# Dispatch of a two-level mixture of experts: layout of the routing rows, one division for two softmaxes, new engine orders

**Trace summary.** One profiled execution on the slowest core, in us unless ns is written; L12 is line 12 of the kernel. 1 busy time (PEld: TensorE's weight loads), 2 busy tenths in 40 slices (PEclk: granted clock), 3 DMA queues, 4 the chain that ended last, 5 costly groups with the idle time before them and its releaser, 6 DMA issues. The chain is left out here.

```text
span 2993.7 us, 65139 instructions
## 1 busy us (share of the span) xinstructions
PE 2821.6 (94%) x22995; PEld 2707.9 (90%) x22995; DVE 1886.5 (63%) x3187; ACT 1459.0 (49%) x3733; POOL 1499.3 (50%) x1500
## 2 busy tenths in 40 slices
PE   5999999999999999999999947886999999999996
PEld 4999999999999999999999937776999999999993
DVE  3566566656656666665666537776777777777764
ACT  4555555455555545555554424443555455445540
POOL 4344443544444354444435434442676767777660
PEclk8999999999999999999999958998999999999999
DMA  4001010110101011010101033454666666666899
GB/s 146 19 27 47 26 47 25 38 36 26 47 26 47 25 37 36 26 47 26 47 25 37 26 116 108 138 136 131 190 206 209 213 211 205 208 213 207 254 311 342
DMA packets 276744, 320.80 MB, mean 107 GB/s; under 512 B 17304, under 2 KB 275608, under 8 KB 276504
## 3 DMA queue, kind: packets, MB, share of 16 engines
q1 hardware_dynamic: 267320, 307.17, 32.8%
q10 hardware_dynamic: 9344, 12.59, 1.1%
HBM read 260.97 MB, written 58.72 MB: 107 GB/s over the span
## 5 line engine op out<-in xcount | busy, mean ns | idle before, releaser
L1707 PE MATMUL u_bank<-x_in,x_w 128*128 128x256 f32 x4608 | 574.2, 283 | 0.0
L1707 PEld LDWEIGHTS u_bank<-x_in,x_w 128*128 128x128 f32 x4608 | 569.2, 192 | 0.1
L1069 POOL TENSOR_TENSOR hT_lo<-h_tmp,hT_hi 128x512 fp32r<-128x512 f32 x192 | 251.9, 1312 | 432.3 <-DVE hT_hi L918 431.1
L1870 POOL TENSOR_TENSOR x_aT<-x_act,x_aT 128x512 fp32r<-128x512 f32 x128 | 299.4, 2339 | 179.5 <-ACT x_aT L1776 179.5
L400 PE MATMUL m_bank<-yT_hi,w_hi 128*128 128x256 f32 x1152 | 340.9, 296 | 0.7
L400 PE MATMUL m_bank<-yT_lo,w_hi 128*128 128x256 f32 x1152 | 322.6, 280 | 0.0
L400 PE MATMUL m_bank<-yT_hi,w_lo 128*128 128x256 f32 x1152 | 322.5, 280 | 0.0
L1866 POOL TENSOR_TENSOR x_w<-expert_raw,x_w 128x768 fp32r<-128x768 f32 x128 | 274.2, 2142 | 95.6 <-DVE x_w L1808 95.6
L1767 ACT ACTIVATE x_gelu<-u_bank,x_b1T 128x256 f32<-128x256 f32 x256 | 121.3, 474 | 405.2 <-PE u_bank L1707 405.2
L1800 DVE TENSOR_TENSOR x_w<-expert_raw,x_w 128x1536 fp32r<-128x1536 f32 x128 | 225.8, 1764 | 102.4 <-ACT x_w L1750 102.4
L1719 PE MATMUL o_bank<-x_w,x_aT 128*128 128x384 f32 x1536 | 287.9, 335 | 1.8 <-POOL x_aT L1870 1.8
(11 more groups left out here) (216 smaller groups left out, 6785.4 us busy)
## 6 DMA issues: line engine op xcount, KB each, us to landing
expert_raw<-in_L_ffn_w_dram SPq DMA_DIRECT2D x384, 384.0 KB, 4.8
ws_raw<-in_L_ffn_w_slot_dram SPq DMA_DIRECT2D x32, 576.0 KB, 7.3
x_in<-in_x_dram SPq DMA_DIRECT2D x32, 384.0 KB
x_res<-in_x_dram SPq DMA_DIRECT2D x32, 384.0 KB, 4.0
residual<-f_sb SPq DMA_DIRECT2D x32, 384.0 KB, 2.5
yn<-yn_sb SPq DMA_DIRECT2D x32, 384.0 KB, 2.5
expert_out<-x_o SPq DMA_DIRECT2D x64, 192.0 KB, 3.0
slots2T<-residual SPq DMA_DIRECT2D x8, 1536.0 KB, 11.8
```

The lines of the kernel that those rows point to most:

```text
L1069: nc.gpsimd.tensor_tensor(hT[i % 3][1][:], h_tmp[i % 2][:], hT[i % 3][0][:].bitcast(F32), ALU.subtract).then_inc(hl.sem, 1)
L1707: mm = pe.matmul(u_bank[n % BANKS][:, g, :], w1s[i % 2][a][:, c, g, c2 * P:(c2 + 1) * P], xT[e % 2][b][:, c, :], start=c == 0 and j == 0, ...
L1870: nc.gpsimd.tensor_tensor(aTs[i % 2][1][:], aT[i % 2][:], aTs[i % 2][0][:].bitcast(F32), ALU.subtract).then_inc(al.sem, 1)
```

**Old kernel.**

- median of 3 runs: 2998.19 us (2991.62 to 3000.15)
- the profiled execution: 2995.9 us, span 2993.7 us
- TensorE busy: 2821.6 us, 94%
- VectorE busy: 1886.5 us, 63%
- ScalarE busy: 1459.0 us, 49%
- GpSimd busy: 1499.3 us, 50%
- first and last logit matmul: 1812.0 and 2075.6 us of the span

**Reference program.**

```python
means = yn.reshape(b, G, E1, m, ns, d).mean(axis=4)
se2 = jnp.einsum('bGkmd,kdf->bGkmf', means, w_slot2)
se2 = se2.reshape(b, G, E1, m, E2, d).transpose(0, 1, 2, 4, 3, 5)
se2 = _l2norm(se2) * scale
logits2 = jnp.einsum('bGksd,bGkemd->bGksem', yn, se2)
disp2 = jax.nn.softmax(logits2, axis=3)                             # over the slots s
comb2 = jax.nn.softmax(logits2.reshape(b, G, E1, S1, E2 * m), -1)   # over the 16 (e, m)
slots2 = jnp.einsum('bGksd,bGksem->bGkemd', yn, disp2)
```

**Modification.** Five edits, all in `dispatch`. (1) `seT` is laid out with the inner expert ahead of the graph, so the copy that fills it writes contiguous runs, and the logit matmuls read it through a strided view in the old order of elements. (2) Both planes of `lg` are multiplied by their reciprocals in one VectorE instruction, in place, instead of one for the dispatch plane and four for the combine blocks. (3) ScalarE copies the four combine blocks from `lg` to `comb` (`comb_blocks`). (4) The transposes of the dispatch weights become a function of their own, `disp_T`, and `exps` waits until those of the group before have read `lg`. (5) The orders of TensorE, ScalarE, VectorE and GpSimd are changed.

```diff
--- before.py
+++ after.py
@@ -1162,7 +1162,7 @@
     yn = [yn0, sb(ctx, "d_yn1", [P, NJ, D])[:],
           slots2T[:, E1 - 1].rearrange("p c b s -> p (c b s)").rearrange("p (j d) -> p j d", d=D)]
     ynT = [ynT0, sb(ctx, "d_ynT1", [P, DC, NJ, P])]
-    seT = sb(ctx, "d_seT", [P, DC, NB, M2, E2])
+    seT = sb(ctx, "d_seT", [P, DC, E2, NB, M2])
     se = [sb(ctx, f"d_se{i}", [P, D]) for i in range(2)]
     msum = sb(ctx, "m_sum", [P, DC, NB * M2 // HB])
     mT = [[sb(ctx, f"mT_{i}_{s}", [P, DC, P], F32R) for s in range(2)] for i in range(HB)]
@@ -1194,8 +1194,8 @@
     wh, wl = S("ws_hi", E2), S("ws_lo", 2 * E2)
     g_full, sq, ve, rs, se_ok, s_full, seT_ok = (S(n, NV) for n in (
         "se_full", "se_ss", "se_ve", "se_rs", "se_ok", "se_T", "seT"))
-    l_full, lmT_ok, mx_ok, sub_ok, ex_ok, sm_ok, rc_ok, disp_ok, c_full, ct_ok = (S(n, HB) for n in (
-        "d_l_full", "d_lmT", "d_max", "d_less_max", "d_exp", "d_sum", "d_recip", "d_disp", "d_c_full", "d_ct"))
+    l_full, lmT_ok, mx_ok, sub_ok, ex_ok, sm_ok, rc_ok, nm_ok, c_full, ct_ok = (S(n, HB) for n in (
+        "d_l_full", "d_lmT", "d_max", "d_less_max", "d_exp", "d_sum", "d_recip", "d_norm", "d_c_full", "d_ct"))
     lm_ok = S("d_lm", HB)
     comb_ok, dT_ok = (S(n, HB * Q) for n in ("d_comb", "d_dT"))
     o_full, o_ok = S("d_o_full", NJ), S("d_o", NJ)
@@ -1333,7 +1333,7 @@
                         for q, rows in enumerate(quarters):
                             two = b + q * (8 // Q)
                             mm = pe.matmul(l_bank[t][rows, j * PAIR:(j + 1) * PAIR], ynT[d % 2][:, c, t * JT + j, rows],
-                                           seT[:, c, two:two + 8 // Q, :, :].rearrange("p b m e -> p (b m e)"),
+                                           seT[:, c, :, two:two + 8 // Q, :].rearrange("p e b m -> p b m e"),
                                            start=c == 0, stop=c == DC - 1)
                 mm.then_inc(l_full.sem, 1)
 
@@ -1366,7 +1366,7 @@
 
             def body(n, d, t):
                 logits(d, 0); route(n, 0); logits(d, 1); route(n, 1); route_T(n, 0)
-                route(n, 2); route_T(n, 1); route(n, 3); back(d, 0); rows(d, 0); rows(d, 1)
+                route(n, 2); back(d, 0); route_T(n, 1); route(n, 3); rows(d, 0); rows(d, 1)
                 route_T(n, 2); route(n, 4); turn(t, 0); rows(d, 2); rows(d, 3); route_T(n, 3); turn(t, 1)
                 route(n, 5); back(d, 1); rows(d, 4); turn(t, 2); route_T(n, 4); route(n, 6); turn(t, 3); rows(d, 5)
                 rows(d, 6); route_T(n, 5); route(n, 7); rows(d, 7); turn(t, 4); turn(t, 5); route_T(n, 6)
@@ -1414,7 +1414,18 @@
                 if d is None:
                     return
                 act.wait_ge(sub_ok.sem, sub_ok.at(d, t + 1))
+                if past(d, 1):
+                    act.wait_ge(dT_ok.sem, dT_ok.at(d - 1, Q * (t + 1)))
                 nc.scalar.activation(lg[t][:], lm[t][:], ACT.Exp).then_inc(ex_ok.sem, 1)
+
+            def comb_blocks(d, t):
+                if d is None:
+                    return
+                act.wait_ge(nm_ok.sem, nm_ok.at(d, t + 1))
+                if past(d, 1):
+                    act.wait_ge(c_full.sem, c_full.at(d - 1, t + 1))
+                for q in quarters:
+                    nc.scalar.copy(comb[t][q, :, q], lg[t][q, 0]).then_inc(comb_ok.sem, 1)
 
             def rows(d, j):
                 if d is None:
@@ -1424,8 +1435,8 @@
                                o_bank[j % 2][:, 0:D].rearrange("p (c q) -> p c q", c=DC)).then_inc(o_ok.sem, 1)
 
             def body(n, d, t):
-                means(n, 1); square(n, 0); exps(d, 0); square(n, 1); square(n, 2); exps(d, 1)
-                ws_high(n, 2); square(n, 3); rows(d, 0); rows(d, 1); ws_high(n, 3)
+                means(n, 1); exps(d, 0); square(n, 0); comb_blocks(d, 0); square(n, 1); ws_high(n, 2); exps(d, 1)
+                square(n, 2); square(n, 3); comb_blocks(d, 1); rows(d, 0); rows(d, 1); ws_high(n, 3)
                 square(n, 4); turn(t, 0); rows(d, 2); rows(d, 3); turn(t, 1); square(n, 5); rows(d, 4)
                 ws_high(t, 0); turn(t, 2); square(n, 6); turn(t, 3); rows(d, 5); rows(d, 6); square(n, 7); rows(d, 7)
                 means(t, 0); turn(t, 4); turn(t, 5); turn(t, 6); turn(t, 7); ws_high(t, 1)
@@ -1470,7 +1481,7 @@
                 dve.wait_ge(s_full.sem, s_full.at(n, v + 1))
                 if past(n, 1):
                     dve.wait_ge(l_full.sem, l_full.at(n - 1, i + 1))
-                nc.vector.tensor_copy(seT[:, :, 32 * i:32 * i + 32, :, e].rearrange("p c b m -> p c (b m)"),
+                nc.vector.tensor_copy(seT[:, :, e, 32 * i:32 * i + 32, :].rearrange("p c b m -> p c (b m)"),
                                       s_bank[:, 0:D].rearrange("p (c q) -> p c q", c=DC)).then_inc(seT_ok.sem, 1)
 
             def logits(d, t):
@@ -1500,13 +1511,14 @@
                 dve.wait_ge(sm_ok.sem, sm_ok.at(d, t + 1))
                 nc.vector.reciprocal(part, total).then_inc(rc_ok.sem, 1)
                 dve.wait_ge(rc_ok.sem, rc_ok.at(d, t + 1))
-                nc.vector.tensor_tensor(lg[t][:, 1], lg[t][:, 1], rc[:, t, 1].unsqueeze(2).broadcast_to([P, JT, PAIR]),
-                                        ALU.mult).then_inc(disp_ok.sem, 1)
-                for q in quarters:
-                    nc.vector.tensor_tensor(comb[t][q, :, q], lg[t][q, 0],
-                                            rc[q, t, 0].unsqueeze(2).broadcast_to([PAIR, JT, PAIR]), ALU.mult
-                                            ).then_inc(comb_ok.sem, 1)
-                dve.wait_ge(disp_ok.sem, disp_ok.at(d, t + 1))
+                flat = lg[t][:].rearrange("p k j q -> p (k j) q")
+                nc.vector.tensor_tensor(flat, flat, part.unsqueeze(2).broadcast_to([P, 2 * JT, PAIR]), ALU.mult
+                                        ).then_inc(nm_ok.sem, 1)
+
+            def disp_T(d, t):
+                if d is None:
+                    return
+                dve.wait_ge(nm_ok.sem, nm_ok.at(d, t + 1))
                 if past(d, 1):
                     dve.wait_ge(o_full.sem, o_full.at(d - 1, JT * (t + 1)))
                 for q in quarters:
@@ -1521,8 +1533,8 @@
                 nc.vector.tensor_copy(ct[t][:].rearrange("p j q -> p (j q)"), w_bank[:]).then_inc(ct_ok.sem, 1)
 
             def body(n, d, t):
-                sums(n, 1); logits(d, 0); means(n, 1); scale(n, 0); norms(d, 0); route_T(n, 0); scale(n, 1)
-                logits(d, 1); scale(n, 2); route_T(n, 1); norms(d, 1); route_T(n, 2); back(d, 0)
+                sums(n, 1); logits(d, 0); means(n, 1); norms(d, 0); scale(n, 0); logits(d, 1); route_T(n, 0); scale(n, 1)
+                disp_T(d, 0); route_T(n, 1); norms(d, 1); scale(n, 2); disp_T(d, 1); back(d, 0); route_T(n, 2)
                 scale(n, 3); scale(n, 4); route_T(n, 3); back(d, 1); scale(n, 5); route_T(n, 4); scale(n, 6); sums(t, 0)
                 route_T(n, 5); scale(n, 7); route_T(n, 6); means(t, 0); route_T(n, 7)
 
@@ -1564,7 +1576,7 @@
                 nc.gpsimd.tensor_tensor(ms[:, 2, v:v + 1], ms[:, 1, v:v + 1], nhalf[:, 0:1], ALU.pow).then_inc(rs.sem, 1)
 
             def body(n, d, t):
-                power(n, 0); power(n, 1); power(n, 2); ws_low(n, 2, 0); ws_low(n, 2, 1); power(n, 3)
+                power(n, 0); power(n, 1); ws_low(n, 2, 0); power(n, 2); ws_low(n, 2, 1); power(n, 3)
                 ws_low(n, 3, 0); power(n, 4); ws_low(n, 3, 1); power(n, 5); ws_low(t, 0, 0); power(n, 6)
                 ws_low(t, 0, 1); power(n, 7); ws_low(t, 1, 0); ws_low(t, 1, 1)
 
```

**After the run.** New time over old: 0.9879, so faster.

The changed kernel takes 2959.97 us (2956.04 to 2960.14), against 2994.9 us for the kernel before in the same comparison: ratio 0.9879, 95% interval 0.9859 to 0.9899, some 35 us less.

What follows compares the result with a forecast made beforehand. TensorE sets the dispatch pace, with 43 us of waits open to the diff. About 11 us (scaled rows), 4 (weight halves) and 4 (copies) sum to 19 us saved: 2,979 us, range 2,960 to 3,002.

Steps and rivals of the forecast that it cites:

- The wait for scaled rows: Dispatch stage, TensorE behind VectorE: lighter division and dispatch transposes moved behind a scaling remove about 11 of 18.0 us.
- The price behind it, 2.45 us of multiplies: VectorE division in dispatch: one 0.73 us multiply and four of 0.43 us per half become one of at most 1.45 us.
- The wait behind GpSimd's weight halves: Dispatch stage, TensorE waiting for GpSimd's low weight halves: high halves cast earlier remove about 4 of 5.5 us.
- The copy of the transposed rows: VectorE copy out of PSUM: 859 ns to about 0.6 us, 15 waits shrink about 0.25 us each, some 4 us together.
- Only those 43 us are open to this diff; the rest is matrix work that it leaves as it is: Dispatch stage, TensorE's waits: 19.3 us for transposed-row copies, 18.0 for scaled rows, 5.5 for GpSimd's weights; matrix work unchanged.
- The gaps at the logit line: TensorE's instruction gaps at the logit matmuls in dispatch, 13.1 us, were to stay.
- its other side: Strided reads double the logit matmuls' 20.5 us and ScalarE blocks delay squares, eating the gain: about 3,018 us; slower 0.12.
- The groups were put at 37.6 us each: Dispatch stage, about 1,785 to 2,130 us of the span: eight groups of some 37.6 us each.

**Why the direction was right and the gain nearly twice what was predicted.**

The changed kernel takes 2959.97 us against 2994.9 us. The main cause is that VectorE is held for less time, ahead of the scalings and copies for which TensorE waits in the dispatch stage. Over seven whole groups, from the first logit matmul of one to that of the eighth, VectorE's busy time falls from 189.8 to 157.1 us, TensorE's waits behind VectorE from 32.3 to 10.9 us, and TensorE's idle time from 47.6 to 13.8 us. Three runs show it. With the one division and the combine blocks copied by ScalarE alone, in the old orders and layout, the kernel takes 2976.31 us (0.9937); with the new orders alone 2981.55 us (0.9948); and with the blocks put back on VectorE in the changed kernel, which adds 17.5 us of copies there, 2969.5 us (0.9925).

The prediction said 2979 us, a gain of 19 us, with a range from 2960 us; the time lies just below it. Over the seven groups, 38.9 us shorter, the gain adds up as follows:

| what changed for TensorE | us |
|---|---|
| waits for scaled rows, copies and GpSimd's weights, 36.8 to 11.1 | 25.7 |
| gaps ahead of the logit matmuls, 8.6 to 1.9 | 6.7 |
| other idle time | 1.4 |
| logit matmuls, strided reads, 17.8 to 23.3 | -5.5 |
| all other matmuls, the same instructions | 10.6 |

The prediction had only the first line, at 19 us, and it had it too small. Step by step, for the waits from 1780 to 2160 us where nothing else is said:

- The wait for scaled rows was to lose about 11 of 18.0 us. It lost 11.6 (6.4 after). The size was right, and in the run with the division alone it fell to 10.0 us by itself. The price behind it, 2.45 us of multiplies in each half of a group, is a mean over unlike halves: 1.51 us, and up to 3.77 us where GpSimd's subtractions run beside them.
- The wait behind GpSimd's weight halves was to lose about 4 of 5.5 us; it is 0.3 us after. It was to go by ScalarE's earlier cast of the high weight halves, and that holds for a small part: with this cast put back late in the changed kernel the wait was 2.0 us, the time 2963.36 us. With the new orders alone it is 0.2 us, with the division alone it grows to 8.7 us; what else in the orders removes it was not isolated.
- The copy of the transposed rows was to come to about 0.6 us and give 4 us of wait. It came to 0.55 us, but the term was too small: its wait fell by 10.6 us (19.3 to 8.7), 8.7 us of it in the seven groups (14.3 to 5.6). It was priced as a shorter copy behind each of the same waits, while the number of waits fell as well, from 15 to 7. Most of that is the orders: from 1805 to 2140 us, where the wait is 17.9 us before, it is 7.7 us with the orders alone and copies of 860 ns, and 15.5 us with the layout alone and copies of 555 ns.
- "Only those 43 us are open to this diff; the rest is matrix work that it leaves as it is": the 43 us are the three waits above. This is the step that failed. Over the seven groups the matmuls other than the logits, the same instructions, take 10.6 us less, 7.8 of it the routing matmuls (110.3 to 102.5 us), and the granted clock is 1.00 instead of 0.95. Before, TensorE stood still for microseconds in a row and then ran its next matmuls at a lower granted clock; waits that fell saved that too. Over the whole stage the 576 routing matmuls take 128.8 us before, 123.5 with the division alone, 122.9 with the orders alone and 118.5 after.
- The gaps at the logit line, 13.1 us, were to stay. They are 6.1 us after. Against that the strided reads, which the prediction kept for its other side, cost 5.9 us of matmul time (20.5 to 26.4). The two nearly cancel: with the layout alone the line goes from 33.6 to 34.5 us of matmuls and gaps together. In all eight kernels the gaps are shorter where the reads are strided: 6.1 to 9.5 us in the four with strided reads, 10.5 to 13.1 in the four without.
- The groups were put at 37.6 us each; before, they take 36.6 us (256.3 us for seven). No term uses that figure.

The clock can be read at one place. Before, the second half of a group's logits, the gap in it, and the matmuls behind (timeline of TensorE: start us, us, line, operation, instructions, idle before):

```profile
1851.74 0.91 PE L1335 MATMUL d_l_bank<-d_seT,d_ynT 128*32 128x32 f32 x83
1855.99 0.32 PE L1335 MATMUL d_l_bank<-d_seT,d_ynT 128*32 128x32 f32 x13 [3.34 <-issue]
1856.24 2.72 PE L1306 MATMUL d_g_bank<-ws,mT 128*128 128x384 f32 x9
```

After, the same instructions:

```profile
1848.45 1.45 PE L1335 MATMUL d_l_bank<-d_seT,d_ynT 128*32 128x32 f32 x83
1850.27 0.41 PE L1335 MATMUL d_l_bank<-d_seT,d_ynT 128*32 128x32 f32 x13 [0.37 <-issue]
1850.61 1.84 PE L1306 MATMUL d_g_bank<-ws,mT 128*128 128x384 f32 x9
```

And before, the granted clock in the gap and right behind it (the columns are the stretch, its length, busy us and instructions of PE, PEld, DVE, ACT and POOL, then the granted clock, the DMA share and GB/s):

```profile
1849.90:1856.00 6.10, 2.76 (x103) 2.39 (x95) 5.14 (x13) 1.53 (x4) 3.34 (x4) 0.99 0.95 234
1856.00:1859.00 3.00, 3.00 (x24) 2.86 (x25) 1.50 (x5) 0.01 (x1) 0.00 (x0) 0.65 0.26 92
```

Behind the gap of 3.34 us the mean clock over 3 us is 0.65 of full speed, a mix of the two levels (2.4 and 1.2 GHz; it is 0.50 from 1857 to 1860 us), and nine routing matmuls take 2.72 us; behind the gap of 0.37 us they take 1.84 us, and the clock stays at 1.00 (1850.6 to 1853.6 us). It is the same at other places before: 0.52 from 1966 to 1969 us behind a gap of 3.80 us, and 0.50 from 1823 to 1826 us behind a wait of 2.14 us for scaled rows.

The break comes after the same 83rd matmul in both kernels, so the gap belongs to that place in the program and only its length changes. From group to group it comes seven matmuls earlier (in the kernel before behind the 76th, 62nd and 55th in later groups; behind the 69th and 48th in other runs), which would fit a place counted in TensorE's instructions; that was not tested. The DMA engines are busy for 0.95 of the stretch with the long gap. What holds TensorE there, and why the gap is shorter after, was not tried: at the 83rd matmul it was 0.66 us with the layout alone, 0.68 with the division alone and 0.90 with the orders alone, so no one part is needed for it.

The layout is the smallest part: alone 2991.32 us (0.9981), and undone in the changed kernel 2964.47 us, about 5 us at either end. The copies save 306 ns each, 19.6 us over 64 (54.9 to 35.3), but most of that does not reach the end of the kernel.

**What to carry to other kernels.**

Read the wait rows for what stands ahead of the awaited instruction on its engine, and price a change there by the waits that end, not only by the instruction that gets shorter. Where the granted clock of the stretch is below 1.00 and some waits last microseconds, add what the matmuls behind them give back: here 10.6 us, over half of the predicted gain. Work that one engine does between two links of another chain is worth moving even to an engine that takes as long for it: the combine blocks cost 18.9 us on ScalarE and 17.5 us on VectorE, and the move is worth about 10 us. When an order is changed, look also at which instructions of VectorE and GpSimd then run side by side.

**What the runs showed of the hardware that was not expected.**

- An f32 copy of 128x384 from PSUM to SBUF takes 858 ns when every fourth word is written and 552 ns when runs are. The Trainium skill, "SBUF — State Buffer", "Door 1: The DMA port swizzle" (its note on cachelines), says that accesses within one 16-byte line run at full speed and that a step to a new line costs extra; with every word in a line of its own the trace agrees.
- With a moving operand (`seT`) whose consecutive words lie 1 KB apart, in fours, the 1536 logit matmuls take 26.4 us in place of 20.5; an unbroken run of 96 takes 1.58 to 1.66 us, where it took 1.03 to 1.51 us. The gaps at that line shrink by about as much.
- The VectorE multiply of 128x256 takes 0.42 us when GpSimd only takes the power of one column beside it, and 1.00 us when a GpSimd subtraction of two SBUF operands is under way (1889.20 to 1890.61); it ends 0.28 us behind that. The Trainium skill, "SBUF — State Buffer", "Who interferes with whom", has the later of two such instructions wait for the first. This trace agrees. Before, the five small multiplies took 1.51 us (0.29 + 1.22) without a subtraction beside them and 3.55 us (1.12 + 2.43) with it.
